# Perceiver cross-attention: where the score matmuls stand in TensorE's order

**Profile.** The page is one execution under the profiler, slowest core; times in us unless marked ns, Lnnn a source line. Parts: engine busy times, 40 slices in busy tenths (PEclk is TensorE's granted clock), DMA queues, the critical chain, the costliest instruction groups (busy, mean ns, idle before and its releaser), DMA issues.

```text
span 1910.1 us, 50764 instructions
## 1 busy us (share of the span) xinstructions
PE 1899.6 (99%) x19347; PEld 1709.3 (89%) x19348; DVE 1199.5 (63%) x2109; ACT 1016.6 (53%) x1136; POOL 4.5 (0%) x17
## 2 busy tenths in 40 slices
PE   9999999999999999999999999999999999999999
PEld 8889999999898999999888999999988999867998
DVE  7576766667667576666766757666676675427322
ACT  5545455555545545555554555545455455544864
POOL 0000000000000000000000000000000000000000
PEclk9999999999999999999999999999999999999999
DMA  7556555555655645555565564555556555464784
GB/s 214 154 153 176 133 154 157 158 155 143 171 145 155 172 130 154 156 159 158 144 170 146 152 169 132 158 152 159 157 151 168 143 148 139 100 233 150 279 299 165
DMA packets 130730, 310.91 MB, mean 163 GB/s; under 512 B 33888, under 2 KB 36960, under 8 KB 112096
## 3 DMA queue, kind: packets, MB, share of 16 engines
q1 hardware_dynamic: 97696, 212.79, 41.9%
q10 hardware_dynamic: 32992, 97.53, 15.8%
HBM read 153.95 MB, written 0.52 MB: 81 GB/s over the span
## 4 chain that ended last, share of the span: by engine, by line
PE 98%; DVE 1%; ACT 0%; DMA 0%; issue 0%; DVEq 0%; ACTq 0%
PE kp L749 25%; PE vp L774 24%; PE sc L790 19%; PE acc L810 18%; PE ps L1572 6%; PE ps L1557 2%; PE py L1585 1%; PE qk_p L1281 1%; PE kp L836 1%; PE vp L853 0%; PE sc L870 0%; DVE w_lo L1208 0%; DVE ln_stats L72 0%; PE kp L1059 0%; PE vp L1050 0%; DMA probs<-wkT_dram 0%
## 5 line engine op out<-in xcount | busy, mean ns | idle before, releaser
L378 ACT ACTIVATE probs<-sc 128x1024 f32<-128x1024 f32 x784 | 769.7, 1025 | 730.4 <-PE sc L790 594.6
L749 PE MATMUL kp<-x_combos,weights_r 128*128 128x256 f32 x4032 | 536.0, 279 | 0.0
L749 PEld LDWEIGHTS kp<-x_combos,weights_r 128*128 128x128 f32 x4032 | 491.4, 188 | 28.7 <-issue 28.4
L774 PE MATMUL vp<-more_weights,x_combos 128*128 128x256 f32 x4032 | 515.6, 277 | 0.0
L774 PEld LDWEIGHTS vp<-more_weights,x_combos 128*128 128x128 f32 x4032 | 485.3, 188 | 0.6 <-issue 0.4
L790 PE MATMUL sc<-rows_r,k_stack_r 96*128 96x256 f32 x3136 | 436.4, 279 | 0.1
L790 PEld LDWEIGHTS sc<-rows_r,k_stack_r 96*128 96x128 f32 x3136 | 396.0, 188 | 2.8 <-issue 1.6
L591 DVE TENSOR_TENSOR parts<-parts,kp 128x512 f32<-128x512 f32 x240 | 164.5, 685 | 327.0 <-PE kp L749 327.0
L810 PE MATMUL acc<-probs,v 128*32 128x256 f32 x6272 | 354.4, 380 | 0.0
L810 PEld LDWEIGHTS acc<-probs,v 128*32 128x32 f32 x6272 | 195.9, 110 | 131.4
L528 DVE TENSOR_TENSOR x_combos<-ctx_raw,x_combos 128x512 fp32r<-128x512 f32 x240 | 166.2, 693 | 8.2
(11 more groups left out here) (164 smaller groups left out, 851.5 us busy)
## 6 DMA issues: line engine op xcount, KB each, us to landing
k_stack_r<-k_rows_hi SPq DMA_DIRECT2D x784, 64.0 KB, 2.3
k_stack_r<-k_rows_lo SPq DMA_DIRECT2D x784, 64.0 KB, 2.4
k_stack_r<-k_stack_r SPq DMA_DIRECT2D x196, 256.0 KB, 3.0
ctx_raw<-ctxT_dram ACTq DMA_DIRECT2D x48, 1024.0 KB, 6.3
weights<-w_all_dram ACTq DMA_DIRECT2D x176, 256.0 KB, 3.6
w_raw<-w_all_dram SPq DMA_DIRECT2D x44, 1024.0 KB, 4.8
weights<-wqk_dram SPq DMA_DIRECT2D x2, 1024.0 KB, 11.7
probs<-wvT_dram SPq DMA_DIRECT2D x2, 512.0 KB, 7.5
```

The lines of the kernel that those rows point to most:

```text
L378: nc.scalar.activation(probs[:, place(par, n), :], sc[g % 2][:], ACT.Sigmoid).then_inc(probs_ready, 1)
L749: last = nc.tensor.matmul(k2[:, r, :], wk[i - 1][:, k, a, r * P:(r + 1) * P], xc[:, i - 1, k, b, :], start=i in FRESH and r == 0 and n == ...
L774: last = nc.tensor.matmul(v2[:, r, :], xc[:, i - 1, k, b, r * P:(r + 1) * P], wv_c[i - 1][:, k, a, :], start=i in FRESH and r == 0 and n == 0,
```

**Old kernel.**

| | before |
|---|---|
| median of three runs | 1910.59 us |
| profiled execution: its own time / span in the trace | 1911.86 / 1910.1 us |
| granted TensorE clock | full speed in nearly all slices |
| TensorE matmul busy | 1899.6 us (99%) |
| VectorE busy | 1199.5 us (63%) |
| ScalarE busy | 1016.6 us (53%) |
| DMA, mean busy share of the queues | 41.9% and 15.8% |
| chain that ended last: TensorE | 98% |
| of it keys / values / scores / weighing (L749, L774, L790, L810) | 25% / 24% / 19% / 18% |

**Task.**

```python
q = (layernorm(x) @ Wq.T).reshape(B, L, H, D) * D ** -0.5        # L = 256, H = 16, D = 32
k = (ctx @ Wk.T).reshape(B, -1, H, D)                            # ctx: 25088 x 512
v = (ctx @ Wv.T).reshape(B, -1, H, D)
scores = sigmoid(einsum('blhd,bshd->bhls', q, k))                # no sum over s is divided out
x = x + einsum('bhls,bshd->blhd', scores, v).reshape(B, L, E) @ Wo.T
x = x + self_attention(layernorm(x)); x = x + mlp(layernorm(x))
```

**Modification.** In `odd` and `even` scores stand only between a value product and the next key product, or beside a stretch of weighing. Unit 0 of each even chunk is scored at the end of the odd chunk before it, so that the units of an even chunk go in twos that begin with an odd number. Of the three key products that were cut in halves around scores, one is left (product 3 of the even chunk, now with two units inside). The weighing in the middle of an even chunk takes five of its units, not six; the one at its end takes eleven, not ten. ScalarE saves the first products of an even chunk behind the sigmoid of unit 0, not of unit 1. The third and fourth piece of the MLP weights is loaded behind unit 12 of the even chunk, not 14, and the first two are scanned behind product 5, not 6.

```diff
                 keys_ahead = k_next and not split_next
+                saved = (0, 3) if par == 0 and not first else (1, 3)
                 for n, at in enumerate(BY_HALF):
                     sigmoid(c, par, n, at, first)
-                    if k_next and n == 1:
+                    if k_next and n == saved[0]:
                         k_part(m)
                         if not keys_ahead:
                             v_part(m)
-                    elif k_next and n == 3:
+                    elif k_next and n == saved[1]:
                         k_first(m)
...
-                    if looped and n in ((10, 15) if par == 1 else (6, 14)):
+                    if looped and n in ((10, 15) if par == 1 else (6, 12)):
                         for t in (0, 1) if n in (10, 6) else (2, 3):
                             scan_piece(t)
...
                 pieces = ({6: ((c, 0), (c, 1))} if par == 1 else
-                          {2: ((c - 1, 2), (c - 1, 3)), 6: ((c, 0), (c, 1)), 7: ((c, 2), (c, 3))})
+                          {2: ((c - 1, 2), (c - 1, 3)), 5: ((c, 0), (c, 1)), 7: ((c, 2), (c, 3))})
...
+                def couple(n):
+                    unit(n)
+                    unit(n + 1)
+
+                def products(i):
+                    keys(i)
+                    values(i)
+
                 def odd():
-                    keys_around(1, pair, 0)
-                    values(1)
-                    pair(1)
-                    keys(2)
-                    values(2)
...
+                    for i in range(1, 6):
+                        couple(2 * i - 2)
+                        products(i)
                     unit(10)
                     weigh(c, 1, range(11), order)
-                    keys_around(6, unit, 11)
-                    values(6)
-                    pair(6)
-                    keys(7)
-                    pair(7)
-                    values(7)
+                    couple(11)
+                    products(6)
+                    couple(13)
+                    products(7)
+                    unit(15)
+                    scores(m, 0, order, True)
 
                 def even():
-                    pair(0)
-                    keys(1)
-                    values(1)
-                    pair(1)
-                    keys(2)
-                    values(2)
-                    pair(2)
+                    products(1)
+                    couple(1)
+                    products(2)
+                    couple(3)
                     weigh(c - 1, 1, range(11, N), order)
-                    weigh(c, 0, range(6), order)
-                    keys_around(3, unit, 6)
+                    weigh(c, 0, range(5), order)
+                    keys(3, (0,))
+                    couple(5)
+                    keys(3, (1,))
                     values(3)
-                    unit(7)
-                    keys(4)
-                    values(4)
-                    pair(4)
...
-                    keys(7)
-                    pair(7)
-                    values(7)
-                    weigh(c, 0, range(6, N), order)
+                    for i in range(4, 8):
+                        couple(2 * i - 1)
+                        products(i)
+                    unit(15)
+                    weigh(c, 0, range(5, N), order)
```

More of the change, by code:

```diff
@@ L899, in values @@
                     v_product(m, i, first, rows)
[L901 to L905, removed]
                 def last_pair(p):
@@ L969, in alone @@
                     weigh(c, par, range(8, N), order, first)
-                def odd():
-                    keys_around(1, pair, 0)
-                    values(1)
-                    pair(1)
-                    keys(2)
-                    values(2)
-                    pair(2)
-                    keys(3)
-                    values(3)
-                    pair(3)
-                    keys(4)
-                    values(4)
-                    pair(4)
-                    keys(5)
-                    values(5)
+                def couple(n):
+                    unit(n)
+                    unit(n + 1)
@@ L995, in even @@
-                def even():
-                    pair(0)
-                    keys(1)
-                    values(1)
-                    pair(1)
-                    keys(2)
-                    values(2)
-                    pair(2)
+                    couple(11)
[4 more added lines that the diff above has]
+                    scores(m, 0, order, True)
+                def even():
+                    products(1)
+                    couple(1)
+                    products(2)
+                    couple(3)
```

**Outcome.** The kernel needs nearly the same time, 0.27% less.

The changed kernel takes 1905.85 us (median of 11 runs, 1904.14 to 1911.65) against 1910.59 us before (11 runs, 1910.14 to 1912.0). The ratio is 0.9973, with a 95% interval of 0.9963 to 0.9984: faster by 0.27%.

A forecast was written before the change was run, and what follows sets the result against it. TensorE was taken to bound the loop without waits, so only switches between kinds of matmul count: 0.16 and 0.06 us make 0.22 us per pair, 5.1 us over 23 pairs, 1905.5 us. Predicted 1905.6 us, range 1903.6 to 1909.2.

The forecast's parts named there:

- Product 7: Scores between key and value product 7 cost 0.08 us, twice in a pair of chunks; removing both saves 0.16 us.
- Scores instead of half a key product behind weighing: Two of three weighing stretches in a pair are now followed by scores, not keys: 2 x 0.03 = 0.06 us saved.
- The sum of the switches: Savings on TensorE from fewer costly switches between kinds of matmul: 0.22 us for a pair, 5.1 us with 23 pairs.
- the half key product that still follows weighing: On TensorE, half a key product behind weighing takes 0.91 us against 0.69 us elsewhere, 0.22 us more.
- two fewer halved products: Two fewer key products cut in halves on TensorE: at most 0.04 us, counted as nothing.
- No new waits: New TensorE waits would come from ScalarE or VectorE; tight at the even chunk's products 5 and 6; none in the sum.
- the fifth sigmoid of the even chunk: In the even chunk, behind two saves and a load: done before its weighing, by under 1 us.
- the first save: First save of an even chunk: 1 us or more to spare.
- The rival: Fifth sigmoid or sum of key product 6 comes 0.3 us late in each pair: 1912.5 us; chance of slower 0.07.

**Why the prediction came out as it did.**

The forecast was 1905.6 us, and 1905.85 us were measured. The main cause of the gain is that matmuls follow each other more closely in TensorE's new order, since costly switches between its kinds are gone: a pair of chunks takes 67.83 us instead of 68.08 us, 0.25 us less in each of 23 pairs, 5.7 us in all, with no wait in either. In parts:

- **Product 7, forecast 0.16 us per pair: right but for 0.02 us.** Scores stood between the key and the value product of number 7 in both chunks, and there the couple of units took 0.95 us for 0.93 and the value product 1.42 us for 1.36. Both are now at the lower figure. What the forecast left out is that the next couple of the odd chunk took 0.91 us then and takes 0.93 now. That the place costs was tested: with scores between six more pairs of products, every value product behind scores took 1.42 us, though no sigmoid was late; with one unit put back ahead of value product 7 of the even chunk, the unit took its plain 0.47 us and the product 1.42 us. So a late sigmoid is not needed for it. It is the value product's 0.06 us that belongs to the place: a couple there, two products behind the last, took its plain 0.92 us, so the couple's 0.02 us came from something else, as its standing one product behind the last.
- **Scores instead of half a key product behind weighing, forecast 0.06 us: right.** With the two halved products put back the pair took 67.89 us, 0.06 us more.
- **The sum of the switches was 0.22 us and measured 0.25 us.** The term at fault is the half key product that still follows weighing, which the forecast left at its old price. It took 0.91 us before and takes 0.88 us now: behind the first two its matmuls start 113 ns apart and no longer 118. The forecast also counted nothing for two fewer halved products, and there the rows have 0.02 us (two fewer units stand alone, at 0.47 us each where a couple takes 0.93), which cancels the 0.02 us of the next couple above. So the rows give 0.16 + 0.06 + 0.03 = 0.25 us. Times 23 that is 5.7 us and not 5.1.
- **No new waits: right.** The forecast had the fifth sigmoid of the even chunk done under 1 us ahead of its weighing and the first save 1 us or more ahead of the product that needs it. In the changed kernel that sigmoid ends at 724.96 us and is weighed from about 726.4 us (weighing begins at 722.37, and nine units of 0.44 us go first), 1.4 us to spare; the save ends at 717.43 for a product that begins at 718.72. The rival, 0.3 us late in each pair, did not come. It was near for the saves: with ScalarE's old order and the new order on TensorE the kernel took 1949.87 us, as key product 2 waited for its save.
- **Not foreseen: the MLP has two speeds.** Its matmuls followed each other 113.3 ns apart in the profiled execution before and 117.8 ns apart in the one after, 160.0 against 166.0 us, with the clock at 1.00 in both. So the profiled executions differ by 1.3 us only. Over all runs the times of both kernels fall into two heaps some 6 us apart; that these are the two speeds is inferred from that distance, and from a kernel with more scores between products, whose profiled execution had the slow MLP and took 1943.22 us where its three others took 1937.7 to 1939.5. In the first measurement none of 11 runs before and three of 11 after were in the upper one; leave those three out and the median is 1904.84 us, 5.75 us below before, which is the 5.7 us of the loop. The forecast of 1905.6 us was therefore 0.8 us too high for like against like, and the upper heap brought the median back to it: part of the nearness is luck. In the next session most runs of both kernels were in the upper heap, 1917.32 before and 1911.22 us after, 6.1 us apart.

The section "Back-to-back issue gap" of the Trainium skill's page TensorE: Matmul & The Clock Gate gives N / 2.4 + 2.5 ns as the gap of an isolated matmul of N columns at the full clock, which is 109 ns for 256 columns (an estimate from that page). It adds that in a stream of weight loads and matmuls both set the spacing, and has 81 ns there for 128 columns and 131 ns for 512. For 256 columns the traces have 113.3 or 117.8 ns, between those two and above the isolated gap. That the same instruction has two levels here is what the measurement shows, and it decides. No run here separates the weight loads from the matmuls.

What stays open: why a value product behind scores takes the slower pitch (118 ns from matmul to matmul for 113) and a key product behind scores doesn't, why the remaining half key product got faster, what chooses the MLP's pitch in an execution, and whether the change shifts the odds of it (none of 11 against three of 11 in one session, 20 of 25 against nine of 10 in the next, don't say).

**What to carry to other kernels.**

When an engine has no idle time left, compare the same group of instructions in different places of the chain: twelve matmuls that take 1.42 us in one place and 1.36 us in another are a gain that needs no work taken away. Move such groups only with the engines that feed them, since here the order alone, without ScalarE's earlier saves and loads, cost 39 us instead of gaining 5. And for gains below half a per cent compare stage by stage before comparing totals, for a stage that the change doesn't touch moved by 6.0 us.

**What the runs showed of the hardware.**

- Matmuls with 128x128 weights and 256 float32r columns have two steady spacings at a granted clock of 1.00, 113.3 and 117.8 ns (mean times of 276 and 281 ns), and one can last for the 1280 matmuls of the MLP.
- The slower one began at every value product behind scores (1.42 us), also at a key product right behind a value product of plain 1.36 us (1.41 us), and it went on into the products behind: 1.41 and 1.41 us with scores put back at product 7 of the odd chunk. The next scores ended it within four matmuls, behind value products and behind a key product alike. Score-like matmuls in the MLP did not end it reliably.
- Two units one product behind the last couple took 1.12 us for 0.93 when unit 0 of the next chunk was the second one, though the sigmoid that it needed had ended 0.04 us before its weights were due.
